# A third slot for the query and key terms, a new order of each engine's work in a turn, and key stores issued by ScalarE

## The diff under test

The terms get three slots, in DRAM, in `q_t` and in `k_t`; chunk c uses slot c % 3. Q's four stores stay with SyncE, and K's four are issued by ScalarE in the middle of its turn. Each of the two banks of scores, of maxima, of S-transposed and of exponentials gets a semaphore of its own. The order of work in a turn is new on TensorE, ScalarE and VectorE; TensorE interleaves halves of the scores of one tile with halves of the transposed scores of the other. The filler matmuls are gone. The second normalisation moves from ScalarE to VectorE, where it needs no negated mean. The running counts (`seen`) are added on GpSimd and start from each region's first row, so that VectorE no longer adds that base; GpSimd writes the token numbers. The sums, thresholds and quantising of experts 6, 7 and 8 move from behind the last turns to turns 3, 4 and 5.

The core of the diff, cut:

```diff
+    SLOTS3 = 3
+    qk_dram = nc.dram_tensor("qk_terms", (SLOTS3, 2, 4, 4, 32, CH), F16).ap()
...
+        LATER = {3: 6, 4: 7, 5: 8}
...
+        def uses(c):
+            return (c // SLOTS3 + 1) * 16
...
-            def store_terms(c, r, used):
-                if used:
-                    sp.wait_ge(terms_loaded[r], twos(c, r, -2) * 5)
-                for qk in range(2):
-                    sp.wait_ge(qk_lo_done, c * 2 + 1 + qk)
-                    carry_waits(sp)
-                    for t in range(4):
-                        part = t % 2 if qk == 0 else t // 2
-                        sp.dma_start(qk_dram[r, qk, :, t], qk_hl[:, r, qk, part, :]).then_inc(terms_stored[r], 16)
-            def load_terms(c, r, used):
-                sp.wait_ge(terms_stored[r], twos(c, r, 0) * 8)
+            def store_terms(c):
+                s = c % SLOTS3
+                if c >= SLOTS3:
+                    sp.wait_ge(terms_loaded[s], uses(c - SLOTS3) * 5)
+                sp.wait_ge(q_lo_done, c + 1)
                 carry_waits(sp)
-                if used:
-                    sp.wait_ge(st_done, (c - 1) * 4)
-                sp.dma_start(q_t[:, r], qk_dram[r, 0].rearrange("m t (d q) n -> (m t d) q n", q=QUADS)).then_inc(terms_loaded[r], 16)
+                for t in range(4):
+                    sp.dma_start(qk_dram[s, 0, :, t], qk_hl[:, c % 2, 0, t % 2, :]).then_inc(q_stored[s], 16)
+            def load_terms(c):
+                s = c % SLOTS3
+                sp.wait_ge(q_stored[s], uses(c) * 4)
+                sp.wait_ge(k_stored[s], uses(c) * 4)
+                carry_waits(sp)
+                if c >= SLOTS3:
+                    for hh in range(2):
+                        sp.wait_ge(st_done[hh], (c - SLOTS3 + 1) * 2)
+                sp.dma_start(q_t[:, s], qk_dram[s, 0].rearrange("m t (d q) n -> (m t d) q n", q=QUADS)).then_inc(terms_loaded[s], 16)
                 for m in range(4):
-                    sp.dma_start(k_t[32 * m:32 * m + 32, r, :, :, m, :].rearrange("p q b s -> p (q b) s"),
-                                 qk_dram[r, 1, m].rearrange("t (d q) (b s) -> (t d) (q b) s", q=QUADS, s=S)).then_inc(terms_loaded[r], 16)
-            store_terms(0, 0, False)
+                    sp.dma_start(k_t[32 * m:32 * m + 32, s, :, :, m, :].rearrange("p q b s -> p (q b) s"),
+                                 qk_dram[s, 1, m].rearrange("t (d q) (b s) -> (t d) (q b) s", q=QUADS, s=S)).then_inc(terms_loaded[s], 16)
+            store_terms(0)
             sp.wait_ge(k_zeroed, 1)
-            load_terms(0, 0, False)
+            load_terms(0)
             load_ffn_weights(1)
-            store_terms(1, 1, False)
-            load_terms(1, 1, False)
+            store_terms(1)
+            sp.wait_ge(k_zeroed, 2)
+            load_terms(1)
             load_x(2)
             load_c(2)
-            store_terms(2, 0, True)
+            store_terms(2)
...
                 if has(k + 3):
-                    store_terms(c + 3, 1 - r, True)
+                    store_terms(c + 3)
                 if has(k + 2):
-                    load_terms(c + 2, r, True)
+                    if k == 0:
+                        sp.wait_ge(k_zeroed, 3)
+                    load_terms(c + 2)
...
+            def add_seen(c, k):
+                pool.wait_ge(onehot_done, c + 1)
+                if k >= 1:
+                    pool.wait_ge(seen_done, c)
+                nc.gpsimd.tensor_tensor(seen2[:, :], seen[:, :], onehot_b[:, 0, :], ALU.add).then_inc(seen_chain, 1)
+                pool.wait_ge(seen_chain, c + 1)
+                pool.wait_ge(pos_done, c + 1)
+                nc.gpsimd.tensor_tensor(seen[:, :], seen2[:, :], onehot_b[:, 1, :], ALU.add).then_inc(seen_done, 1)
...
             def body(c, r, k):
-                if has(k):
-                    scores_st(c * 2, r, 0, k)
-                    scores_a(c * 2 + 1, r, 1, None)
                 if has(k - 1):
-                    attend(c * 2 - 1, 1 - r, 1, k - 1 + 1)
+                    if k - 1 in LATER:
+                        pe.wait_ge(thr_done, LATER[k - 1] + 1)
+                    attend(c * 2 - 1, 1 - r, 1)
+                if has(k + 3):
+                    if k < 2:
+                        pe.wait_ge(q_lo_done, c + 3)
+                    turn_x(c + 3, 1 - r, k + 3)
                 if has(k + 1):
                     proj_v(c + 1, lambda: pe.wait_ge(attnT_ready, c - 1) if has(k - 2)
-                           else pe.wait_ge(qk_lo_done, (c + 3) * 2))
-                if has(k + 3):
-                    if k < 2:
-                        pe.wait_ge(qk_lo_done, (c + 3) * 2 - 1)
-                    turn_x(c + 3, 1 - r, k + 3)
+                           else pe.wait_ge(k_lo_done, c + 3))
                 if has(k):
-                    turn_negmax(c * 2 + 1, 1, lambda: pe.wait_ge(dest_done, c - 2) if has(k - 3)
-                                else pe.wait_ge(negmaxT_ready, c * 2 + 1))
+                    scores_a(c * 2 + 1, 1, 0)
                 if has(k + 3):
                     proj_q(c + 3, 1 - r)
+                if has(k):
+                    scores_st(c * 2, 0, 1)
                 if has(k - 2):
                     turn_n2(c - 2, r, lambda: pe.wait_ge(v_done, (c + 2) * 2) if has(k + 1)
                             else pe.wait_ge(attnT_ready, c - 1))
                 if has(k):
-                    scores_st(c * 2 + 1, r, 1, k + 1)
+                    scores_a(c * 2 + 1, 1, 1)
+                    scores_st(c * 2, 0, 0)
                 if has(k + 3):
                     proj_k(c + 3, k + 3, lambda: pe.wait_ge(hT_ready, c - 1) if has(k - 2)
                            else pe.wait_ge(v_done, (c + 2) * 2))
                 if has(k - 2):
-                    route(c - 2, lambda: pe.wait_ge(negmaxT_ready, c * 2 + 2) if has(k)
+                    route(c - 2, lambda: pe.wait_ge(negmaxT_ready, c * 2 + 1) if has(k)
                           else pe.wait_ge(dest_done, c - 2))
                 if has(k):
-                    attend(c * 2, r, 0, k)
-                if has(k + 1):
-                    scores_a(c * 2 + 2, 1 - r, 0, twos(c, r, 1) * 5)
+                    attend(c * 2, r, 0)
+                    turn_negmax(c * 2 + 1, 1, lambda: pe.wait_ge(shifted_done, c - 1) if has(k - 2)
+                                else pe.wait_ge(negmaxT_ready, c * 2 + 1))
                 if has(k - 1):
-                    turn_attn(c - 1, 1 - r, lambda: pe.wait_ge(qk_lo_done, (c + 4) * 2) if has(k + 3)
+                    turn_attn(c - 1, 1 - r, lambda: pe.wait_ge(k_lo_done, c + 4) if has(k + 3)
                               else pe.wait_ge(hT_ready, c - 1) if has(k - 2)
                               else pe.wait_ge(v_done, (c + 2) * 2))
+                if has(k - 2):
+                    count(c - 2, k, lambda: pe.wait_ge(negmaxT_ready, c * 2 + 2) if has(k)
+                          else pe.wait_ge(shifted_done, c - 1))
                 if has(k + 1):
-                    turn_negmax(c * 2 + 2, 0, lambda: pe.wait_ge(shifted_done, c - 1) if has(k - 2)
+                    scores_a(c * 2 + 2, 0, 1)
+                    scores_a(c * 2 + 2, 0, 0)
+                if k in LATER:
+                    pe.wait_ge(attn_done, c * 2 + 1)
+                    sums(LATER[k], AV)
+                if has(k):
+                    scores_st(c * 2 + 1, 1, 1)
+                if has(k - 1):
+                    proj_o(c - 1, lambda: pe.wait_ge(q_lo_done, c + 4) if has(k + 3)
+                           else pe.wait_ge(x2_done, c - 1))
+                if has(k):
+                    scores_st(c * 2 + 1, 1, 0)
+                if has(k + 1):
+                    turn_negmax(c * 2 + 2, 0, lambda: pe.wait_ge(dest_done, c - 1) if has(k - 2)
                                 else pe.wait_ge(negmaxT_ready, c * 2 + 2))
-                if has(k - 1):
-                    proj_o(c - 1, lambda: pe.wait_ge(qk_lo_done, (c + 4) * 2 - 1) if has(k + 3)
-                           else pe.wait_ge(x2_done, c - 1))
-                if has(k - 2):
-                    count(c - 2, k, lambda: pe.wait_ge(negmaxT_ready, c * 2 + 3) if has(k + 1)
-                          else pe.wait_ge(shifted_done, c - 1))
-                if k == NCH:
-                    pe.wait_ge(max_done, NT * 2)
-                    pe.wait_ge(e_done, NT * 2)
-                    for e in range(6, 9):
-                        sums(e, (A[0], A[1], ST[0])[e - 6])
             chunks(pe, body)
...
+            def store_k(c):
+                s = c % SLOTS3
+                if c >= SLOTS3:
+                    act.wait_ge(terms_loaded[s], uses(c - SLOTS3) * 5)
+                act.wait_ge(k_lo_done, c + 1)
+                carry_waits(act)
+                for t in range(4):
+                    nc.scalar.dma_start(qk_dram[s, 1, :, t], qk_hl[:, c % 2, 1, t // 2, :]).then_inc(k_stored[s], 16)
...
                 if has(k - 2):
                     act.wait_ge(shifted_done, c - 1)
```

(207 more changed lines are left out.)

95 lines of the change are left out of this document (45 added, 50 removed).

## What the kernel has to compute

```python
def block(x, ctx):                                  # (64, 64, 128) each, float32
    h = layernorm(x)
    Q, K, V = (t @ W.T + b for t in (h, ctx, ctx))  # 16 heads of 8 features
    e = softmax(mask(Q @ K.T / sqrt(8)))            # window |i - j| <= 64: nothing is masked at 64 tokens
    x = x + (e @ V) @ Wo.T + bo
    n = layernorm(x)
    h = layernorm(n) * gamma + beta
    p = softmax(h @ router_w.T)                     # 8 experts, the best one is used
    shared = silu(h @ tern(sw1).T) @ tern(sw2).T    # tern: weights rounded to -1, 0, 1 times a row's mean size
    routed = silu(h @ tern(ew1[best]).T) @ tern(ew2[best]).T
    return x + shared + max(p) * routed
```

## The kernel as it stood

| | before |
|---|---|
| measured time | 348.31 us (346.73 to 348.75, 3 runs) |
| profiled execution, its own time | 350.12 us |
| its span | 348.1 us |
| granted TensorE clock over the span | 0.895 |
| busy: TensorE matmul, VectorE, ScalarE, GpSimd | 262.6, 193.8, 181.7, 123.5 us |
| TensorE busy and granted clock, 104 to 161 us | 51.03 us, 1.00 |
| the same, 161 to 218 us | 50.78 us, 0.97 |
| the same, 218 to 240 us | 17.48 us, 0.78 |
| filler matmuls (L582) | 96, 22.9 us busy, mean 351 ns |
| `normalise2` on ScalarE (L895) | 32, 14.0 us busy, mean 485 ns |

### One profiled run, no edit

The page is one execution under the profiler, slowest core; times in us unless marked ns, Lnnn a source line. Parts: engine busy times, 40 slices in busy tenths (PEclk is TensorE's granted clock), DMA queues, the critical chain, the costliest instruction groups (busy, mean ns, idle before and its releaser), DMA issues.

```text
span 348.1 us, 10604 instructions
## 1 busy us (share of the span) xinstructions
PE 262.6 (75%) x3493; PEld 220.0 (63%) x3494; DVE 193.8 (56%) x857; ACT 181.7 (52%) x449; POOL 123.5 (35%) x176
## 2 busy tenths in 40 slices
PE   1576986587898989898989888968107798799860
PEld 0365765475777767676768767748005687698850
DVE  4443375466667756774677555645852645365530
ACT  1445264163676656665766555552007667467720
POOL 7910011021454235423532244443200446445562
PEclk9996599698999999998999999976556999899995
DMA  6144665753455345534553461010013334334210
GB/s 225 52 102 143 171 216 166 207 170 75 119 132 140 84 102 134 136 88 105 136 129 100 109 170 48 28 38 32 26 49 95 104 92 130 86 84 130 68 35 0
DMA packets 64496, 37.05 MB, mean 106 GB/s; under 512 B 36782, under 2 KB 59570, under 8 KB 64192
## 3 DMA queue, kind: packets, MB, share of 16 engines
q1 hardware_dynamic: 61632, 30.07, 33.3%
q0 software_dynamic: 2816, 6.37, 5.3%
HBM read 20.60 MB, written 16.33 MB: 106 GB/s over the span
## 4 chain that ended last, share of the span: by engine, by line
PE 31%; SPq 26%; DMA 13%; DVE 11%; issue 9%; POOL 5%; ACT 4%; POOLq 1%; DVEq 0%; ACTq 0%
SPq L365 14%; PE bank L801 9%; DMA k_t<-qk_terms 8%; SPq L374 7%; PE bank L782 3%; DMA qk_terms<-qk_hl 3%; PE bank L787 2%; PE bank L615 2%; PE bank L632 2%; DVE negmax L1052 2%; POOL rstd L487 1%; PE bank L547 1%; PE bank L599 1%; SPq L372 1%; PE bank L603 1%
## 5 line engine op out<-in xcount | busy, mean ns | idle before, releaser
L524 POOL DMA_INDIRECT out<-o_rows,o_idx x40 | 39.4, 984 | 51.0 <-DVE o_idx L1348 43.4
L1052 DVE TENSOR_REDUCE negmax<-bank 128x8 bf16<-128x512 f32 x64 | 42.1, 683 | 15.1 <-PE bank L574 15.1
L487 POOL TENSOR_TENSOR rstd<-w2var,minus_half 128x2 f32<-128x2 f32 x16 | 11.2, 700 | 104.8 <-DVE w2var L1094 104.8
L881 ACT ACTIVATE e_t<-bank,lne 128x512 f32<-128x512 f32 x64 | 42.0, 684 | 7.2 <-PE bank L603 6.9
L801 PE MATMUL bank<-t,g 128*128 128x128 f32 (+1 forms) x320 | 41.4, 285 | 0.0
L499 POOL DMA_INDIRECT rows_by_expert<-rows,dest x32 | 32.1, 1003 | 21.2 <-issue 13.9
L615 PE MATMUL bank<-v_t,e_t 128*64 128x18 f32 x1024 | 35.9, 213 | 4.2 <-DVE attn L1064 3.6
L801 PEld LDWEIGHTS bank<-t,g 128*128 128x128 f32 x320 | 38.8, 199 | 0.0
L615 PEld LDWEIGHTS bank<-v_t,e_t 128*64 128x64 f32 x1024 | 33.3, 139 | 8.3 <-ACT e_t L881 4.5
L599 PE MATMUL bank<-negmaxT,sel 128*128 128x128 bf16 x256 | 34.0, 224 | 0.9 <-ACT negmaxT L875 0.8
L603 PE MATMUL bank<-q_t,k_t 128*128 128x64 f16 x512 | 34.1, 196 | 0.0
(11 more groups left out here) (166 smaller groups left out, 617.1 us busy)
## 6 DMA issues: line engine op xcount, KB each, us to landing
qk_terms<-qk_hl SPq DMA_DIRECT2D x128, 64.0 KB
in_rows<-rows_by_expert SPq DMA_DIRECT2D x40, 130.0 KB, 2.1
q_t<-qk_terms SPq DMA_DIRECT2D x16, 256.0 KB
k_t<-qk_terms SPq DMA_DIRECT2D x64, 64.0 KB
w_in<-in_ffn SPq DMA_DIRECT2D x3, 768.0 KB, 5.5
rows_by_expert<-zeros SPq DMA_DIRECT2D x8, 130.0 KB, 2.6
x_all<-in_x SPq DMA_DIRECT2D x1, 1024.0 KB, 6.3
c_t<-in_ctx SPq DMA_DIRECT2D x1, 1024.0 KB, 8.6
```

The source lines that it names most:

```text
L524: nc.gpsimd.indirect_dma_start(out, bass.IndirectOffsetOnAxis(ap=o_idx[:, r, i:i + 1], axis=0), o_rows[:, r, i, :], None, bounds_check=TOK ...
L881: fn(e_t[:, i, hh].rearrange("p a b c -> p (a b c)"), ST[hh][:, :], ACT.Exp, bias=lne_col, scale=SCALE).then_inc(e_done, 1)
L1052: v.tensor_reduce(negmax[:, i, 8 * hh:8 * hh + 8], A[hh][:, :].rearrange("p (a b) -> p a b", b=S), X, ALU.max, negate=True).then_inc(max_d ...
```

## Expected

Once a third slot broke the terms' round trip, TensorE was to bound a full turn at 10.3 us; 348.3 less 12 (ten turns), 4 (first turns), 1 (last turns), 8 (tail), plus 3 (expert work) gave 326 us, range 316 to 339.

## On the chip

The edit cost 13.5% of the run time.

The changed kernel takes 399.0 us (394.2 to 404.4, 10 runs) where the kernel before takes 350.8 us (346.7 to 355.4, 10 runs): a ratio of 1.135, 95% interval 1.128 to 1.143. It is slower by 48 us; 326 us was predicted. Times are medians of all executions, while a ratio compares only those within 1.5% of a kernel's fastest, and two of the experiments (K's stores on SyncE, attention products later) have one such execution each, 360.3 and 355.9 us, and so no ratio. The profiled execution took 396.6 us, its span is 394.8 us, and the granted clock over it is 0.773, where it was 0.895.

A forecast was written before the change was run, and what follows sets the result against it.

The forecast's parts named there:

- The round trip of the terms: Turns 2 to 12: storing terms and loading them back, not arithmetic, sets 11.5 us per turn; a third slot breaks this loop.
- The three pieces that were said to add up: Within a turn's wait chain: 4.60 us issuing eight stores, 3.16 us K's four loads, 4.68 us until they landed, without overlap.
- What then bounds a turn is TensorE: Full turns after the change: TensorE's 9.8 us, less fillers, plus about 1.3 us and some tenths, gives 10.3 us.
- The gain of 12 us over ten turns: Turns 2 to 12: each full turn 1.2 us shorter, 12 us in all.
- New waits between engines add some tenths: In each full turn: waits newly created between engines cost only some tenths of a us.
- The sum: Whole kernel: 348.3 - 12 - 4 - 1 - 8 + 3 = 326 us.
- The rival on the missing fillers: Turns without filler matmuls: clock falls to 0.8, about 12.7 us a turn, about 356 us; chance of slower 0.07.
- The first turns: Turns 0 and 1 wait on the same slots and give 4 us more.
- The tail: After the last turns: an 11 us stretch of expert sums, thresholds and quantising up to 247.60 us gets 8 us shorter.
- What the moved expert work costs in turns 3 to 5: Sums, thresholds and quantising of three experts, moved inside turns 3 to 5, cost 3 us there.

## Looking back

### Why the prediction was wrong

The prediction was 326 us, and the measured time is 399.0 us. The main cause: the new arrangement makes TensorE wait for ScalarE in every turn, behind K's store issues and behind exponentials asked for just before; and without filler matmuls those waits also let TensorE's granted clock fall to 0.65. From turn 6 to turn 12 a turn went from 11.39 to 16.75 us. Of these 5.36 us, 2.9 are the clock (with the fillers alone put back the turn is 13.82 us at a clock of 1.00). Of the 2.4 us left at full clock 1.0 goes when K's stores are also issued by SyncE (12.80 us, at a clock of 0.96), and 1.2 when the attention products also stand later (11.60 us, at 1.00). The shares depend on the order in which the repairs are made: moving K's stores back to SyncE alone returned most, 31 of 48 us (368.3 us) and 3.8 us a turn, since it removed waits and raised the clock from 0.65 to 0.85 at once.

- **The round trip of the terms is on the path, and the change breaks it: right.** The chain of waits after has 1% of SyncE's queue and 1% of transfers, where it had 26% and 13%. The three pieces that were said to add up, 4.60 us of stores, 3.16 us of K's loads and 4.68 us until they landed, overlap a little: the landing (from 122.46 us) began 1.0 us before the issuing of K's loads ended.
- **"What then bounds a turn is TensorE", at 10.3 us: wrong, the step that failed first.** With the third slot alone put into the old kernel a turn took 11.22 us in place of 11.39, and the kernel 347.6 us, 0.9% less. The 9.8 us per turn was read from turns without new terms. In full turns another chain lay just under the transfers: through TensorE, VectorE, GpSimd and ScalarE, with 4.8 us of the 11.2 outside TensorE between the output projection and the next projection of x. The gain of 12 us over ten turns was 0.5 us.
- **"New waits between engines add some tenths": wrong, and the larger miss.** They add 2.4 us a turn at full clock. The sum counted K's issues as a load on an engine that is busy 52%; what counts is where they stand. They held ScalarE for 2.45 us in the turn shown, and the output projection waited 1.23 us for a copy of 0.38 us. The Trainium skill's page "DMA: Bandwidth & Descriptors", under "Issuing engines are not separate DMA queues", says that issuing from several engines only saves the issue time of the sequencer; here SyncE was saved that time and ScalarE, which was on the path, paid it.
- **The order of TensorE's work was not examined: an omission.** In the new order the attention product follows close behind the scores that its exponentials are made from, and from 104 to 218 us its matmuls wait 12.0 us for ScalarE, where they waited 0.3 us. With fillers and K's stores put back that wait was still 12.8 us; with the products also moved later, no wait of the matmuls was left in the list, and 0.4 us of their weight loads.
- **The clock: left out of the sum, and its rival taken too lightly.** The sum kept the clock as it was, and 2.9 us a turn were lost to it. The rival on the missing fillers had the direction right, its chance of 0.07 was far too low, and its size too small: it took the clock at 0.8 and a turn of 12.7 us, 356 us in all (with 2.4 us more in each of the ten turns of the sum it would be 350), and the clock was 0.65. It also took the missing fillers as sufficient: without them the old order keeps a clock of 0.94 from 104 to 218 us and takes 353.1 us where it took 350.0 with them. From 104 to 218 us the clock fell this far only where fillers were missing and TensorE waited. The page "TensorE: Matmul & The Clock Gate" of the Trainium skill says, under "Loop structure matters more than you think", that the loop nest decides whether matmuls run at the high clock, with a long wait for a transfer before each matmul as the bad case; the trace agrees in direction, for waits on ScalarE: 0.65 from 161 to 218 us with its store issues and 0.82 without them.
- **The first turns: no gain.** Turns 0 and 1 were forecast to give 4 us. They took 29.1 us in place of 32.4, but began 4.2 us later, so turn 2 began at 81.41 us where it began at 80.61.
- **The tail: right in sign, mis-sized.** From the last attention product to the first row load it took 23.8 us where it took 27.3 us: 3.5 us less, and 8 were forecast. What the moved expert work costs in turns 3 to 5 was put at 3 us. In the kernel with the fillers and K's stores put back and the attention products moved later, turns 4 and 5 took 13.28 and 13.27 us and the turn behind them 11.66, all at a clock of 1.00: 1.6 us a turn, some 5 us in all as an estimate.

Not settled: the kernel with these three repairs still takes 362.1 us beside 351.6 us of the kernel before. Its turn 2 runs at a clock of 0.65 and takes 15.14 us, and the stretch from turn 12 to the first row load is 4.8 us longer than before. The second normalisation on VectorE, the counts on GpSimd, the semaphores per bank and the expert work were not taken back one at a time.

### What to carry to other kernels

When a long wait is to be removed, take it away alone first or look for the chain just under it: an engine's time in turns that lack part of the work is not the bound of a full turn. Before an instruction that issues transfers moves to a computing engine, look at what stands behind it in that engine's order and who waits for it, not at the engine's busy share. Keep independent work between the matmuls that feed another engine and those that need its answer: here every such wait was paid in time and, without other matmuls to fill it, again in clock.

### What the runs showed of the hardware that was not expected

- A store issue of 64 KB takes ScalarE's sequencer a median of 0.56 us (64 of them in the changed kernel, up to 1.42 us), much like the 0.53 us on SyncE in the kernel before. In the turn shown ScalarE began no other work in the 2.45 us of four such issues.
- The same fillers were worth 2.9 us a turn in the changed kernel (16.75 to 13.82 us, clock from 0.65 to 1.00 over turns 6 to 12), and 0.1 us a turn in two others: with K's stores on SyncE (12.92 to 12.80 us, clock from 0.85 to 0.96) and in the kernel before (11.49 to 11.39 us, clock 0.98 with and without them).
